# Grouped attention on one core: another order of the steps, and the projection in another PSUM bank

**Profile.** How to read it: one execution, slowest core, us unless ns; L and a number is a source line. 1 busy time by engine, 2 the same in 40 slices (tenths; PEclk the granted TensorE clock), 3 DMA queues, 4 the chain that set the end, 5 groups by cost and what they waited for, 6 DMA issues and landing times. The chain is left out here.

```text
span 2635.2 us, 40558 instructions
## 1 busy us (share of the span) xinstructions
PE 2160.3 (82%) x13860; PEld 1691.5 (64%) x13860; DVE 1468.8 (56%) x3930; ACT 1000.2 (38%) x2247; POOL 131.4 (5%) x191
## 2 busy tenths in 40 slices
PE   3588777766997788499899989999979997588875
PEld 2344444435996322399899967888879995355543
DVE  6633334365666899756632226777742227655547
ACT  2244333333222332122244435555534444333434
POOL 2100000020000100100000000000000000000000
PEclk9776756677998899599989989999979998666678
DMA  5000000000000000000000004444300000000000
GB/s 155 2 1 0 0 1 0 0 28 1 1 0 1 0 0 0 32 1 0 1 1 0 0 19 132 125 125 124 123 12 0 0 0 0 1 1 0 0 1 16
DMA packets 47119, 59.65 MB, mean 23 GB/s; under 512 B 7089, under 2 KB 44689, under 8 KB 46323
## 3 DMA queue, kind: packets, MB, share of 16 engines
q1 hardware_dynamic: 47023, 58.43, 7.3%
HBM read 32.20 MB, written 26.21 MB: 22 GB/s over the span
## 5 line engine op out<-in xcount | busy, mean ns | idle before, releaser
L701 ACT ACTIVATE m2a_hid<-psum,m_b 128x256 f32<-128x256 f32 x256 | 100.2, 474 | 114.6 <-PE psum L55 114.5
L701 ACT ACTIVATE m2b_hid<-psum,m_b 128x256 f32<-128x256 f32 x256 | 100.2, 474 | 114.6 <-PE psum L55 114.5
L686 PE MATMUL psum<-m_w,m2a_hid 128*128 128x128 f32 x1024 | 126.2, 277 | 0.0
L686 PE MATMUL psum<-m_w,m2b_hid 128*128 128x128 f32 x1024 | 126.2, 277 | 0.0
L686 PEld LDWEIGHTS psum<-m_w,m2b_hid 128*128 128x128 f32 x1024 | 122.1, 194 | 0.6
L686 PEld LDWEIGHTS psum<-m_w,m2a_hid 128*128 128x128 f32 x1024 | 122.1, 194 | 0.6
L719 DVE SCALAR_TENSOR_TENSOR m2b_acc<-psum,m2b_gates,m2b_acc 128x128 f32<-128x128 f32 x128 | 39.0, 347 | 148.7 <-PE psum L686 148.7
L719 DVE SCALAR_TENSOR_TENSOR m2a_acc<-psum,m2a_gates,m2a_acc 128x128 f32<-128x128 f32 x128 | 39.0, 347 | 148.3 <-PE psum L686 148.3
L2026 ACT ACTIVATE a_p<-a_p,a_nmax 128x256 f32<-128x256 f32 x128 | 64.0, 500 | 143.3 <-DVE a_nmax L2053 143.3
L1769 DVE TENSOR_REDUCE a_nmax<-psum 128x2 f32<-128x512 f32 x128 | 83.0, 687 | 50.3 <-PE psum L1610 50.3
L1056 DVE TENSOR_TENSOR_SCAN a1s_clamped<-a1s_clamp_coef,a1s_bounds 128x1024 f32<-128x1024 f32 x48 | 108.6, 2265 | 0.0
(11 more groups left out here) (608 smaller groups left out, 5728.7 us busy)
## 6 DMA issues: line engine op xcount, KB each, us to landing
a_scratch<-a_pos SPq DMA_DIRECT2D x64, 384.0 KB, 2.7
a_shifted<-a_scratch SPq DMA_DIRECT2D x64, 256.0 KB, 3.1
m_w<-in_m_w SPq DMA_DIRECT2D x1, 2048.0 KB
arena<-in_m_w SPq DMA_DIRECT2D x1, 2048.0 KB, 9.2
arena<-in_m_up SPq DMA_DIRECT2D x1, 1760.0 KB, 7.1
a_w<-in_a_w SPq DMA_DIRECT2D x1, 1536.0 KB, 7.8
out<-X SPq DMA_DIRECT2D x1, 1024.0 KB, 5.1
m_down<-in_m_down SPq DMA_DIRECT2D x1, 880.0 KB
```

The source lines that it names most:

```text
L686: last = nc.tensor.matmul(ps_y(e % 2)[:, t * D:(t + 1) * D], hid[:, e % 2, c * SEQ + t * P:c * SEQ + (t + 1) * P], m.m2_w2[:, e, c, :], st ...
L701: last = nc.scalar.activation(hid[:, e % 2, c * SEQ:(c + 1) * SEQ], ps_up(e % 2)[:, c * SEQ:(c + 1) * SEQ], ACT.Gelu, bias=m.m2_b1[:, e * ...
```

**Old kernel.**

| what | value |
|---|---|
| median of 3 runs | 2624.93 us (2624.47 to 2628.53) |
| the profiled execution: its time, its span | 2637.31 us, 2635.2 us |
| TensorE (PE) busy | 2160.3 us, 82% of the span |
| weight loads (PEld) busy | 1691.5 us, 64% |
| VectorE (DVE) busy | 1468.8 us, 56% |
| ScalarE (ACT) busy | 1000.2 us, 38% |
| GpSimd (POOL) busy | 131.4 us, 5% |
| mean granted TensorE clock | 0.843 of full speed |

**Task.**

```python
x = hidden
x = x + global_latent_attn(rmsnorm(x, norm1_w), g_wq, g_kv_down, g_k_up, g_v_up, g_wo)
x = x + local_gqa_attn(rmsnorm(x, norm2_w), l_wq, l_wk, l_wv, l_wo)
```

**Patch.** In `grouped_attention` the four lists are put in another order, and a new frame calls them.

- `threaded_two_ahead` takes the place of `threaded`: first unit, a loop of two turns with two units each, then three units written out, then the tail: six copies of the unit. A flag `later` tells the unit that a batch n + 2 exists.
- VectorE: the norm (`start_a`, `start_b`) is made at groups 6 and 7 for batch n + 2; the first two batches' are in `first`. `start_d` is at group 3, `start_d2` and `normalise(n, 0)` at 4, `end_c(n - 1)` and `start_e` at 5, `normalise(n, 1)` at 6 behind the new `start_a`; the third and fourth `normalise` of a batch are at groups 0 and 2 of the next.
- TensorE: `start_a`, `start_b`, `start_c` at groups 0, 1, 2 (before 1, 2, 3), `start_d` at 5 (before 6), `turn_back` and `values` of the older batch and the ends one step later.
- ScalarE: every exponential comes first in its group; q is copied behind exponential 6, the logarithm and exponential of the norm behind exponential 4.
- The projection's result goes to bank 4 instead of bank 7. `start_d` waits for `y_used` now, for one `normalise` fewer, and `turn_back(n, 1)` for the copy of k.
- GpSimd: the powers of the norm run two batches ahead.

The diff, cut to its core:

```diff
+def threaded_two_ahead(eng, first, unit, tail):
+    first()
+    unit(0, 0, False, True, True)
+    with eng.Fori(0, NB // 2 - 2) as i:
+        unit(1, 2 * i + 1, True, True, True)
+        unit(0, 2 * i + 2, True, True, True)
+    unit(1, NB - 3, True, True, True)
+    unit(0, NB - 2, True, True, False)
+    unit(1, NB - 1, True, False, False)
+    tail(1, NB - 1)
...
-        ps_y = m.psum[:, 7, SEQ:2 * SEQ]
+        ps_y = m.psum[:, 4, 0:SEQ]
...  TensorE, start_d and turn_back
-                    pe.wait_ge(o_ready, 4 * n - 2)
+                    pe.wait_ge(o_ready, 4 * n - 3)
+                if not isinstance(n, int) or n > 1:
+                    pe.wait_ge(y_used, n - 1)
...
-                if j:
+                if j or not isinstance(n, int) or n:
                     pe.wait_ge(o_ready, 4 * n + j)
-                elif not isinstance(n, int) or n:
-                    pe.wait_ge(y_used, n)
+                if j == 1 and (not isinstance(n, int) or n < NB - 1):
+                    pe.wait_ge(kT_ready, n + 2)
...  TensorE, unit (new)
+                    if g == 0 and prev:
+                        turn_back(1 - u, n - 1, 2)
+                        values(1 - u, n - 1, 3)
+                    if g == 2 and prev:
+                        turn_back(1 - u, n - 1, 3)
+                    if g in (4, 6):
+                        turn_back(u, n, g // 2 - 2)
                     if g in (2, 4, 6):
                         values(u, n, g // 2 - 1)
+                    if g < 3 and next:
+                        (start_a, start_b, start_c)[g](1 - u, n + 1)
+                    if g == 3 and prev:
+                        end_a(1 - u, n - 1)
+                    if g == 4 and prev:
+                        end_b(1 - u, n - 1)
+                    if g == 5 and next:
+                        start_d(1 - u, n + 1)
+                    if g == 7 and next:
...
             def tail(u, n):
+                turn_back(u, n, 2)
                 values(u, n, 3)
...  ScalarE, unit (new)
+                    exps(u, n, g)
+                    if g == 0 and next:
+                        start_b(1 - u, n + 1)
+                    if g == 1 and prev:
+                        move_values(1 - u, n - 1, 3)
+                    if g == 1 and next:
+                        start_c(1 - u, n + 1)
+                    if g in (3, 5, 7):
+                        move_values(u, n, g // 2 - 1)
+                    if g == 4 and prev:
+                        end_b(1 - u, n - 1)
+                    if g == 4 and next:
                         start_d(1 - u, n + 1)
+                    if g == 6 and next:
                         start_e(1 - u, n + 1)
...  VectorE, unit (new)
+                    if g in (0, 2) and prev:
+                        normalise(1 - u, n - 1, 2 + g // 2)
+                    if g == 3 and next:
+                        start_d(1 - u, n + 1)
+                    if g == 4 and next:
+                        start_d2(1 - u, n + 1)
                     if g == 4:
                         normalise(u, n, 0)
+                    if g == 5 and prev:
+                        end_c(1 - u, n - 1)
+                    if g == 5 and next:
+                        start_e(1 - u, n + 1)
+                    if g == 6 and prev and local:
+                        residual_end(nc, dve, m, xn, n - 1)
+                    if g == 6 and later:
+                        start_a(u, n + 2)
+                    if g == 6:
                         normalise(u, n, 1)
+                    if g == 7 and later:
+                        start_b(u, n + 2)
```

More of the change, by code:

```diff
@@ L1293, in first, with unit @@
                 scores(0, 0, 0)
-            def unit(u, n, prev, next):
+            def unit(u, n, prev, next, later):
                 for g in range(GROUPS):
@@ L1300, in unit @@
                         scores(u, n, g + 1)
-                    if next and g == 6:
-                        start_d(1 - u, n + 1)
+                    if g == 0 and prev:
[5 more added lines that the diff above has]
+                        turn_back(u, n, g // 2 - 2)
                     if g in (2, 4, 6):
                         values(u, n, g // 2 - 1)
-                    if g == 0 and prev:
-                        values(1 - u, n - 1, 3)
-                    if next and g == GROUPS - 1:
+                    if g < 3 and next:
[7 more added lines that the diff above has]
+                    if g == 7 and next:
                         pe.wait_ge(e_ready, GROUPS * n + g)
@@ L1326, in tail @@
                 end_b(u, n)
-            threaded(pe, first, unit, tail)
+            threaded_two_ahead(pe, first, unit, tail)
         @block.scalar
@@ L1371, in first, with unit @@
                 start_e(0, 0)
-            def unit(u, n, prev, next):
+            def unit(u, n, prev, next, later):
                 for g in range(GROUPS):
-                    if next and g == 5:
+                    exps(u, n, g)
[10 more added lines that the diff above has]
+                    if g == 4 and next:
                         start_d(1 - u, n + 1)
-                    if next and g == 7:
+                    if g == 6 and next:
                         start_e(1 - u, n + 1)
[L1379 to L1387, removed]
             def tail(u, n):
@@ L1391, in tail @@
                 end_b(u, n)
-            threaded(act, first, unit, tail)
+            threaded_two_ahead(act, first, unit, tail)
         @block.vector
@@ L1474, in first, with unit @@
                 start_d2(0, 0)
+                start_a(1, 1)
+                start_b(1, 1)
                 start_e(0, 0)
-            def unit(u, n, prev, next):
+            def unit(u, n, prev, next, later):
                 for g in range(GROUPS):
[L1479 to L1489, removed]
+                    if g in (0, 2) and prev:
+                        normalise(1 - u, n - 1, 2 + g // 2)
+                    if g == 3 and next:
                         start_d(1 - u, n + 1)
+                    if g == 4 and next:
+                        start_d2(1 - u, n + 1)
                     if g == 4:
                         normalise(u, n, 0)
-                    if next and g == 5:
-                        start_d2(1 - u, n + 1)
-                    if g == 5:
+                    if g == 5 and prev:
[7 more added lines that the diff above has]
+                    if g == 6:
                         normalise(u, n, 1)
[L1497 to L1500, removed]
+                    if g == 7 and later:
+                        start_b(u, n + 2)
             def tail(u, n):
+                normalise(u, n, 2)
                 normalise(u, n, 3)
@@ L1506, in tail, with first, unit @@
                     residual_end(nc, dve, m, xn, n)
-            threaded(dve, first, unit, tail)
+            threaded_two_ahead(dve, first, unit, tail)
         @block.gpsimd
         def _(pool):
-            def unit(u, n, prev, next):
-                if next:
-                    norm_power(nc, pool, m, rn, n + 1)
+            def first():
+                norm_power(nc, pool, m, rn, 0)
+                norm_power(nc, pool, m, rn, 1)
+            def unit(u, n, prev, next, later):
                 if prev and local:
                     norm_power(nc, pool, m, xn, n - 1)
+                if later:
+                    norm_power(nc, pool, m, rn, n + 2)
             def tail(u, n):
@@ L1519, in tail @@
                     norm_power(nc, pool, m, xn, n)
-            threaded(pool, lambda: norm_power(nc, pool, m, rn, 0), unit, tail)
+            threaded_two_ahead(pool, first, unit, tail)
 def latent_and_local_attention(nc, m):
```

**Outcome.** The kernel now needs 2.7% less time.

The changed kernel took 2559.86 us (median of 4 runs, 2553.29 to 2568.21) against 2624.98 us of the kernel before. The ratio of the runs is put at 0.9731, 95% interval 0.9706 to 0.9756; the two medians divide to 0.9752, inside the interval. By the medians that is 65 us less where 46 were forecast (2579 us, range 2540 to 2612). The profiled execution took 2568.21 us, its span is 2566.4 us.

A forecast was written before the change was run, and what follows sets the result against it. Bound: in two attentions, TensorE's work at a granted clock plus its stops. Batches of 21 and 20 us gain 6 x 2.5 + 6 x 5.3 = 47, ends +4 and -5: 46 us off 2625, 2579 us; range 2540 to 2612.

The forecast's parts named there:

- The chain of 7.0 us: VectorE's chain from projection to `start_d`, 7.5 local; leaves TensorE a stop of 2.9 us at full speed, none at half.
- The full-speed work: TensorE's work per batch in both attentions at full clock: 14.2 us global, 12.7 local, using a ratio of 0.585.
- The stops that go: TensorE's stops at `turn_back(n, 1)` (7.7 us in 4 global, 25.1 in 6 local) and before next first scores (1.5 us).
- q's copies: ScalarE copies q after exponential 6, covered by TensorE steps: the 1.5 us stop goes; uncovered, 9 us each part.
- Norms two ahead, bank 4, longer code, more waits at 0: Four terms taken as 0: early norms, projection's bank, two added waits a batch (bound 1 us), added code copies (bound 6).
- Ends and first intervals, -5 and +4: Both attentions: longer tails cost 2.5 us each, 5 in all; first intervals, with no older batch, gain 4 us.
- the clock after a stop: Rest of TensorE's batch beyond the chain, at full speed 0.35 of its time global, 0.2 local: 13.8 and 12.1 us.
- The reason given for the clock: Full-speed share taken somewhat under what batches had, because the stop is one piece: 0.35 global, 0.2 local.
- the first, the clock up: Rival: clock stays up as stops shrink; batches 17.1 and about 16 us, gain 93, time 2532; chance 0.15.
- The second: Rival: clock stays down for the rest of each batch; 24.3 and 21.3 us, gain 18, time 2607; chance 0.17.
- the third: Rival: waits line up on VectorE at `turn_back(n, 1)` and `turn_back(n, 2)`; 32 us slower, 2657; chance 0.05.
- The fourth: Rival: stops only move, keeping their sum of 4.6 and 6.7 us; 2625, within 0.2%; chance 0.04.

The follow-up runs named there:

- experiment 1: The changed kernel with q copied behind the move of values 2 again, as before the change; ratio 0.9909 to the kernel before.
- experiment 4: The changed kernel with three unused products put into TensorE's stop before `start_d` in each batch; ratio 0.9605 to the kernel before.
- experiment 7: The kernel before with two lines exchanged on VectorE, `normalise(n, 0)` ahead of `start_d`; ratio 1.0063 to the kernel before.
- experiment 10: The changed kernel with the edits of experiment 1 and experiment 4 together; ratio 0.9817 to the kernel before.
- experiment 11: As experiment 10, with one more unused product in the 1.5 us stop before the next batch's first scores; ratio 0.9688 to the kernel before.
- experiment 2: The changed kernel with the norms made one batch ahead, not two; ratio 0.9721 to the kernel before.
- experiment 3: The changed kernel with the projection's result back in bank 7 and the waits that needs; ratio 0.9727 to the kernel before.
- experiment 12: The kernel before, old order, with unused products in its stops before turn-back 1 and before the next batch's first scores; ratio 0.9831 to the kernel before.
- experiment 6: The changed kernel with `normalise` 0 ahead of `start_d2` on VectorE and `start_d` on TensorE behind scores 7; ratio 0.9732 to the kernel before.
- experiment 8: The kernel of experiment 6 with one unused product ahead of scores 7; ratio 0.9576 to the kernel before.

**Why the prediction was right, and where it was off.**

The 2559.86 us lie just under the forecast's own band (2560 to 2598) and within the range. The stops went and came as described; the gain was under-priced by nearly a third, mainly because TensorE had its full clock for more of a batch than was assumed.

- *The chain of 7.0 us*: measured 6.98. The stop at full speed was to be 2.9 us and is 3.2 in every global batch, 2.9 to 3.0 in three local ones. In the other three, where part of the work beside the chain ran at 0.50, it is 1.8 to 1.9; with nearly all of it at 0.50 (local batches of experiment 1) it is 0.2, near the "none" of the forecast.
- *The full-speed work*, 14.2 and 12.7 us from a ratio chosen between 0.55 and 0.68: 14.25 and 12.74 in experiment 4.
- *The stops that go*: both went. Experiment 7 shows that taking away the largest one alone gains nothing: it marks where the preparation chain is met.
- *q's copies*: the stop was priced at 9 us in each part if its cover were lost. Experiment 1 lost 6 x 4.4 = 26 global and 6 x 1.9 = 11 local. Experiments 10 and 11 show that the missing part is the clock.
- *Norms two ahead, bank 4, longer code, more waits at 0*: the first two agree with experiments 2 and 3 in the total, though bank 4 shortens the stops of a batch by 0.7 and 1.1 us; the last two have no sign in the profile and were not tried alone.
- *Ends and first intervals, -5 and +4*: first intervals gave 4.7. From the last q copy to what follows, the global part ends 3.1 us earlier and the local one 5.7 later, a net loss near 3, of which the clock at the ends has a share that was not separated.
- *The term that was mis-sized* is the clock after a stop: "the rest at full speed for 0.35 of its time global and 0.2 local". With the whole chain at full speed, for which no reason was given, that made full speed 0.57 of a global batch and 0.51 of a local one: not "somewhat under what the batches have now" (0.44 and 0.32 by the clock of the earlier trace rows) but over it. The rows of 0.88 and 0.77 say 0.76 and 0.54. So in the global part the clock is the miss: TensorE busy 16.1 us a batch for 17.9. In the local part it is about half: busy 16.0 us for 16.7, and stops and small waits 2.6 us for 3.3. A global batch of 19.3 for 21 is 6 x 1.7 = 10 us, a local one of 18.6 for 20 is 8; the two profiled executions differ by 69 us, their medians by 65, where 46 were forecast.
- *The reason given for the clock*, that one piece of stop would cost more of it than several, is not settled. In the old global batches, with several stops each, the clock stood at 0.50 for 3 to 17 us at a time; in the changed global part, with one, for 3 to 7. But in the changed local part, with one stop too, it stood there for 14 to 17 us after three of the six stops (from 340.3, 377.9 and 401.7 us), with TensorE busy nearly all of that time, and from the last stop to the end of the part; after the other two, of 1.8 us, it did not fall. What decides how soon it comes back is open.
- *Rivals*: the first, the clock up, was half the truth and came true once the stop was filled (experiment 4). The second did not come: no full batch ran at half speed throughout (and its 21.3 us should have been 21.7, since at half speed TensorE's 7.9 us of work outlast the chain's 7.5); the local ones with the lowest clock, 0.66, took 20.2 us. Nor did the third: its waits add up to 0.9 us in six local batches. The fourth falls with the stops, from 4.6 and 6.7 to 3.2 and 2.6.

**What to carry to other kernels.**

Price a stop of TensorE twice: its length, and the clock of what follows. Here a stop of 1.5 us cost 4.4 us in a global batch beside another stop (experiment 1), 3.1 in four of six where it alone was left (experiment 10 against 4), and 1.55 when the clock was held (experiment 11). Before reordering for a stop that a profile shows, ask which chain it waits for: moving the waiting step alone only moved the stop here (experiment 7). Where one stop is left over, unused products of its length are a cheap trial of what the clock is worth. Let them begin on a wait and end with the stop; those of experiment 12 that began on none came with longer stops elsewhere. With the clock free, compare orders by stops and busy time in each part, since the clock can hide what an order costs (experiment 3).

**What the runs showed of the hardware.**

- Busy share does not tell the clock: 88% busy with 0.70 in experiment 6, 88% with 1.00 in experiment 8, in the same part of the kernel. The Trainium skill, "TensorE: Matmul & The Clock Gate", section "Why this matters for your kernels", asks for work without long gaps between bursts (the prediction cites it without the "long"); these runs agree in direction, but stops of 1.5 us and less were enough to lose the clock here (experiments 6 and 10), though not every time (three batches of experiment 6). Nor does unbroken work bring the clock back at once: in the local batches of experiment 1 TensorE was busy 13.3 us on end at 0.50 (358.7 to 372.0).
- The same instruction list runs at several rates: global batches of 17.05 and of 19.7 to 21.2 us stand in one profile (experiment 6). The changed kernel's runs spread by 0.6%, and the slower a run the lower its mean clock (2553 us at 0.868, 2568 at 0.860); the kernel before spread by 0.15% beside it, but by 0.8% on another chip (2622 us at 0.851, 2643 at 0.841). So a difference of half a per cent between two orders can be the clock's pattern alone.
